# Transformer block in fp32 on one core: both halves of the attention scores issued in one run in slot 0

## What was changed

In the steady step, `scores` of both halves are issued in slot 0, before query units 1 and 2 (before: half 0 in slot 1, half 1 in slot 2); half 1 waits for the rotation of unit 0. DVE does gates 0 and 1 and then four maxima in slot 0, ahead of the rotation of unit 1 (before: gate 0 and gate 1 in slots 0 and 1, two maxima in slot 1 and two in slot 2). The exponentials on ACT move up by a slot, and the copy of the first latent group stands behind the first two groups of block 3 and not behind the first half of block 2. The third probability transpose goes into bank[1] and not into bank[3]: it now waits for a copy of the first one, and no longer for gate 4. `attend`'s results and the waits on gates move with the banks. The first `gate_up` chunk of a tile starts with the high half of x2t and takes the low half last. In `last`, both halves of the scores run together, the second shift stands ahead of the first sums, the copies of the probabilities come earlier, and the feed-forward chunks are spread differently between the attention pieces; `down` of five chunks goes ahead of the first x2 transpose.

```diff
--- before.py
+++ after.py
@@ -169,19 +169,19 @@
         fold_banks = [by_bank[:, 3:5], by_bank[:, 6:8]]
         f_bank = [bank[0], bank[1], bank[1], bank[2], bank[3], bank[0]]
         s_bank = [bank[2], bank[3], bank[4], bank[0]]
-        p_bank = [bank[1], bank[4], bank[3], bank[4]]
-        c_bank = [bank[2], bank[1], bank[0], bank[3]]
+        p_bank = [bank[1], bank[4], bank[1], bank[4]]
+        c_bank = [bank[2], bank[3], bank[0], bank[1]]
         o_bank = [bank[2], bank[4]]
         d_bank = [bank[0], bank[4]]
         x2_bank, x_bank, kv_bank = [bank[1]], bank[2], bank[3]
 
-        f_last = {NT - 2: [q_ps[0], q_ps[1], bank[1], lat_ps, bank[1], q_ps[1]],
-                  NT - 1: [bank[3], bank[1], lat_ps, bank[4], bank[0], q_ps[0]]}
+        f_last = {NT - 2: [q_ps[0], bank[1], lat_ps, bank[1], lat_ps, bank[1]],
+                  NT - 1: [bank[2], bank[3], bank[1], bank[4], bank[0], lat_ps]}
         p_last = {NT - 1: [bank[2], bank[3], bank[4], bank[0]]}
         c_last = {NT - 1: [q_ps[1], q_ps[0], bank[2], bank[3]]}
         o_last = {NT - 1: [bank[4], bank[0]]}
-        d_last = {NT - 2: [q_ps[0], q_ps[1]], NT - 1: [q_ps[1], bank[2]]}
-        x2_last = {NT - 1: [bank[2]]}
+        d_last = {NT - 2: [q_ps[1], q_ps[0]], NT - 1: [bank[2], bank[3]]}
+        x2_last = {NT - 1: [lat_ps]}
 
         def of_tile(banks, last_banks, tile, n=0):
 
@@ -671,20 +671,18 @@
                         for i in range(5, len(ffn_parts)):
                             check_ffn(i)
                     if n == 4 and attention:
-                        exp(u, 2, range(BLK))
+                        exp(u, 3, range(2))
                         copy_latent(t, 0)
-                        exp(u, 2, range(BLK, 2 * BLK))
-                    if n == 5 and attention:
-                        exp(u, 3)
+                        exp(u, 3, range(2, 2 * BLK))
                     if 5 <= n <= 6 and attention:
                         copy_prob_t(u, n - 5)
                     if n == 11 and more:
                         copy_xt(t + 1)
-                    if n == 3 and attention:
+                    if n == 2 and attention:
                         exp(u, 1)
                     if n == 6 and ending:
+                        tanh(v, 5)
                         high_hidden(v, 4)
-                        tanh(v, 5)
                     if n in (4, 7, 10) and not (n == 4 and attention or peeled(t, 0)):
                         copy_latent(t, n // QC - 1)
                     if n == 7 and attention:
@@ -692,9 +690,10 @@
                         copy_ctx(u, 0)
                         copy_prob_t(u, 3)
                         copy_ctx(u, 1)
-                    if 1 <= n <= 2 and ending:
-                        high_hidden(v, n - 1)
-                    if n == 2 and attention:
+                    if n == 1 and ending:
+                        high_hidden(v, 0)
+                        high_hidden(v, 1)
+                    if n == 1 and attention:
                         exp(u, 0)
                     if 4 <= n <= 5 and ending:
                         high_hidden(v, n - 2)
@@ -706,6 +705,8 @@
                         tanh(v, 1)
                     if 3 <= n <= 5 and ending:
                         tanh(v, n - 1)
+                    if n == 3 and attention:
+                        exp(u, 2)
                     if n == 8 and attention:
                         copy_ctx(u, 2)
                         copy_ctx(u, 3)
@@ -746,29 +747,29 @@
                 copy_latent(u, GROUPS - 1)
                 tanh(v, 0)
                 high_hidden(v, 0)
+                for s in range(SUBS):
+                    begin_y(v, s)
                 exp_even(u, 0)
                 exp_shifted(0)
                 tanh(v, 1)
                 exp_even(u, 1)
+                exp_shifted(1)
                 copy_prob_t(u, 0)
+                copy_prob_t(u, 1)
                 high_hidden(v, 1)
                 tanh(v, 2)
-                exp_shifted(1)
+                copy_ctx(u, 0)
+                copy_prob_t(u, 2)
+                copy_ctx(u, 1)
+                copy_prob_t(u, 3)
+                high_hidden(v, 2)
                 tanh(v, 3)
-                copy_prob_t(u, 1)
-                high_hidden(v, 2)
+                copy_ctx(u, 2)
+                copy_ctx(u, 3)
                 tanh(v, 4)
-                copy_ctx(u, 0)
-                copy_ctx(u, 1)
-                copy_prob_t(u, 2)
                 high_hidden(v, 3)
-                copy_prob_t(u, 3)
                 tanh(v, 5)
                 high_hidden(v, 4)
-                for s in range(SUBS):
-                    begin_y(v, s)
-                copy_ctx(u, 2)
-                copy_ctx(u, 3)
                 high_hidden(v, 5)
                 copy_x2t(u)
                 for j in range(HC):
@@ -977,11 +978,12 @@
                     if n == 11 and more:
                         split_xt(t + 1)
                     rope(t, n)
-                    if n < 2 and ending:
-                        gate(v, n)
-                    if 1 <= n <= 2 and attention:
-                        maxima(u, 2 * n - 2)
-                        maxima(u, 2 * n - 1)
+                    if n == 0 and ending:
+                        gate(v, 0)
+                        gate(v, 1)
+                    if n == 0 and attention:
+                        for c in range(TB):
+                            maxima(u, c)
                     if 2 <= n <= 3 and attention:
                         inverses(u, n - 2)
                     if n == 3 and ending:
@@ -990,8 +992,11 @@
                         inverses(u, 2)
                     if n == 5 and attention:
                         inverses(u, 3)
-                    if 4 <= n <= 6 and ending:
-                        gate(v, n - 1)
+                    if n == 4 and ending:
+                        gate(v, 3)
+                    if n == 6 and ending:
+                        gate(v, 4)
+                        gate(v, 5)
                     if n == 7 and attention:
                         split_ctx(u, 0)
                         split_ctx(u, 1)
@@ -1033,26 +1038,27 @@
                 shift(u, 0)
                 maxima(u, 2)
                 maxima(u, 3)
+                shift(u, 1)
                 sums(u, 0)
                 inverses(u, 0)
                 inverses(u, 1)
-                shift(u, 1)
                 gate(v, 1)
-                gate(v, 2)
                 sums(u, 1)
                 inverses(u, 2)
                 inverses(u, 3)
-                gate(v, 3)
-                gate(v, 4)
+                gate(v, 2)
                 split_ctx(u, 0)
                 split_ctx(u, 1)
-                gate(v, 5)
+                gate(v, 3)
                 split_ctx(u, 2)
                 split_ctx(u, 3)
+                gate(v, 4)
+                residual(u, 0, True)
+                gate(v, 5)
+                norm2(u, 0)
+                residual(u, 1, True)
                 low_rest(v)
-                for s in range(SUBS):
-                    residual(u, s, True)
-                    norm2(u, s)
+                norm2(u, 1)
                 scale_down(v, 0)
                 split_x2t(u)
                 scale_down(v, 1)
@@ -1205,8 +1211,8 @@
                     pe.wait_ge(gate_done, HC * (u - 1) + 3)
                 if b == 1 and not last:
                     pe.wait_ge(exp_done, TB * u + 4)
-                if b == 2 and ending and not last:
-                    pe.wait_ge(gate_done, HC * (u - 1) + 5)
+                if b == 2 and not last:
+                    pe.wait_ge(prob_t_ready, TB * u + 1)
                 for i in range(BLK):
                     cols = slice(i * P, (i + 1) * P)
                     mm = pe.transpose(of_tile(p_bank, p_last, u, b)[:, cols], prob[:, b, cols], ident[:])
@@ -1216,7 +1222,7 @@
 
                 pe.wait_ge(prob_t_ready, TB * u + 2 * s + 2)
                 if ending and not last:
-                    pe.wait_ge(gate_done, HC * (u - 1) + 4 + 2 * s)
+                    pe.wait_ge(gate_done, HC * (u - 1) + 5 + s)
                 pe.sem_inc(attend_begun, 1)
                 for b in (2 * s, 2 * s + 1):
                     for quarter in range(2):
@@ -1245,8 +1251,10 @@
 
             def gate_up(v, j, whole, last=False):
 
-                if j == 0:
+                if j == 0 and last:
                     pe.wait_ge(x2t_ready, v + 1)
+                if j == 0 and not last:
+                    pe.wait_ge(x2t_hi, v + 1)
                 if j == 2 and not last:
                     pe.wait_ge(gate_done, HC * v + 2)
                 if j == 3 and not last:
@@ -1256,7 +1264,12 @@
                 parts = [(j * P, 0)] if j == HFULL else [(j * P, 0), (HID + HREST + j * P, TILE)]
                 for at, col in parts:
                     steps = [(k, ws, xs) for k in range(KX) for ws, xs in THREE if not (whole and ws == LO)]
+                    low_behind = j == 0 and col == 0 and not last
```

(33 more changed lines are left out.)

## The program it belongs to

```python
def xattn(hidden_q, kv_c):                       # H=16 heads, K=128, D_CQ=192, D_C=64, R=64
    q_hk  = (hidden_q @ Wq.T).reshape(B, S, H, K)
    q_big = rope(einsum('bshk,hkq->bshq', q_hk, w_kc_q))
    kv_r  = rope(kv_c)
    q_r   = einsum('bshq,hqr->bhsr', q_big, W_qr)
    k_r   = einsum('bld,hdr->bhlr', kv_r, W_kr)
    attn  = softmax(einsum('bhsr,bhlr->bhsl', q_r, k_r))
    ctx_c = einsum('bhsl,bld->bhsd', attn, kv_r)
    ctx   = einsum('bhsd,hkd->bhsk', ctx_c, w_kc_kv) ...
    return ctx @ Wo.T
def ffn(x):                                      # HID=704, weights (int - 128) * scale
    return down(silu(gate(x)) * up(x))
x = x + xattn(layernorm(x), ctx_512)
x = x + ffn(layernorm(x))
```

## Where the time went without the edit

| | |
|---|---|
| time before, median of 3 runs | 423.9 us (422.42 to 424.57) |
| the profiled execution | 423.44 us, span 421.6 us |
| PE busy | 394.4 us, 94% |
| DVE busy | 297.2 us, 70% |
| ACT busy | 205.8 us, 49% |
| POOL busy | 223.0 us, 53% |
| PE busy in the stretch 190 to 233 us (one step) | 42.06 of 43 us |
| PE busy in the stretch 277 to 320 us (one step) | 42.05 of 43 us |
| PE busy in the stretch 363 to 421 us | 47.51 of 58 us, granted clock 0.94 |
| PE waiting for `gate` (DVE L922) at the probability transposes (L1212) | 5.7 us in 6 waits, longest 1.0 us |
| PE waiting at `gate_up` (L1260) for the low half of x2t (DVE L911) | 2.0 us in 2 waits, longest 1.4 us |

### Profiler output for the unedited kernel

One profiled execution on the slowest core, in us unless ns is written; L12 is line 12 of the kernel. 1 busy time (PEld: TensorE's weight loads), 2 busy tenths in 40 slices (PEclk: granted clock), 3 DMA queues, 4 the chain that ended last, 5 costly groups with the idle time before them and its releaser, 6 DMA issues.

```text
span 421.6 us, 12270 instructions
## 1 busy us (share of the span) xinstructions
PE 394.4 (94%) x4549; PEld 348.3 (83%) x4549; DVE 297.2 (70%) x661; ACT 205.8 (49%) x781; POOL 223.0 (53%) x224
## 2 busy tenths in 40 slices
PE   7999979899999999999999999999999999996985
PEld 6888767797879898898979988898979887975784
DVE  3569946586868876687768777687678686767554
ACT  3249629403862259413951267423950376328514
POOL 1259637343773458535763568335853578343324
PEclk9999989999999999999999999999999999999799
DMA  8995031102100031002200130002200110011000
GB/s 290 334 290 173 17 77 46 36 20 59 49 26 20 24 108 29 25 25 72 59 25 19 37 87 25 25 25 81 56 25 22 44 57 23 22 39 38 2 27 28
DMA packets 34111, 26.21 MB, mean 62 GB/s; under 512 B 12064, under 2 KB 33440, under 8 KB 34080
## 3 DMA queue, kind: packets, MB, share of 16 engines
q1 hardware_dynamic: 27936, 20.47, 16.7%
q10 hardware_dynamic: 6144, 5.32, 4.4%
HBM read 15.28 MB, written 2.10 MB: 41 GB/s over the span
## 4 chain that ended last, share of the span: by engine, by line
PE 57%; ACT 22%; DVE 12%; issue 6%; POOL 2%; SPq 1%; DMA 0%; POOLq 0%; ACTq 0%; DVEq 0%
PE banks L1144 18%; ACT prob L551 16%; PE banks L1234 10%; PE banks L1167 8%; PE banks L1260 4%; PE banks L1275 4%; PE banks L1225 4%; PE banks L1212 2%; DVE rowmax L860 2%; PE banks L1086 2%; DVE tanh_g L919 2%; ACT tanh_g L593 2%; DVE qsin L832 2%; DVE tanh_g L922 2%; PE banks L1385 1%
## 5 line engine op out<-in xcount | busy, mean ns | idle before, releaser
L1144 PE MATMUL banks<-xt,a_w 128*128 128x256 f32 x1152 | 159.8, 288 | 2.6 <-DVE a_w L941 1.6
L1144 PEld LDWEIGHTS banks<-xt,a_w 128*128 128x128 f32 x1152 | 143.6, 190 | 8.8 <-issue 3.6
L447 POOL TENSOR_TENSOR q_long<-q_long,qsin 128x512 f32<-128x512 f32 x64 | 83.2, 1300 | 105.3 <-DVE qsin L832 105.3
L551 ACT ACTIVATE prob<-banks,rowmax 128x64 f32<-128x64 f32 x224 | 69.1, 408 | 9.2 <-DVE rowmax L860 9.2
L534 ACT ACTIVATE latent<-banks 128x512 f32<-128x512 f32 (+1 forms) x39 | 20.4, 544 | 96.4 <-PE banks L1167 96.4
L832 DVE TENSOR_TENSOR qsin<-banks,ropeq 128x512 f32<-128x512 f32 x96 | 65.3, 680 | 0.0
L831 DVE TENSOR_TENSOR q_long<-banks,ropeq 128x512 f32<-128x512 f32 x64 | 43.8, 685 | 26.2 <-PE banks L1144 25.3
L551 ACT ACTIVATION_READ_ACCUMULATOR prob<-banks,rowmax 128x1 f32 x224 | 61.1, 302 | 0.0
L447 POOL TENSOR_TENSOR q_mixed<-q_mixed,qsin 128x512 f32<-128x512 f32 x32 | 41.0, 1281 | 30.5 <-DVE qsin L832 30.3
L1260 PE MATMUL banks<-x2t,gu_w 128*128 128x256 f32 x352 | 52.2, 292 | 3.4 <-DVE x2t L911 2.0
L1260 PEld LDWEIGHTS banks<-x2t,gu_w 128*128 128x128 f32 x352 | 45.0, 191 | 10.2 <-issue 5.0
(11 more groups left out here) (94 smaller groups left out, 533.3 us busy)
## 6 DMA issues: line engine op xcount, KB each, us to landing
q_short<-q_mixed SPq DMA_DIRECT2D x256, 32.0 KB, 1.9
xn<-in_x SPq DMA_DIRECT2D x8, 256.0 KB, 3.0
wq_in<-in_wq SPq DMA_DIRECT2D x8, 256.0 KB, 6.7
wq_in<-in_wo_t ACTq DMA_DIRECT2D x4, 512.0 KB, 5.2
xres<-in_x SPq DMA_DIRECT2D x8, 256.0 KB, 2.6
out_y<-y SPq DMA_DIRECT2D x16, 128.0 KB, 1.7
wkcq_in<-in_w_kc_q SPq DMA_DIRECT2D x8, 192.0 KB, 6.5
gu_in<-in_gate_up_t ACTq DMA_DIRECT2D x2, 704.0 KB, 7.8
```

What stands on the lines that cost most here:

```text
L447: pool.tensor_tensor(q, q, qsin[:, n % 2, :], ALU.add).then_inc(q_summed, 1)
L551: last = act.activation(prob[:, b, cols], s_bank[2 * (b // 2) + g % 2][:, at:at + S], ACT.Exp, bias=rowmax[:, b, g:g + 1], accum_out=rowsu ...
L1144: mm = pe.matmul(q_ps[n % 2][:, half * TILE:(half + 1) * TILE], a_w[:, ws, k, g, kind, half, :], xt[:, xs, k, :], start=(i == 0), stop=(i ...
```

## A guess before measuring

The prediction took PE to bound the kernel where the change acts. From 423.9 us it took 1.5 (six steps), 0.9 (ending) and 0.2 (x2t), giving 421.3 us, range 418.3 to 424.4.

## Timing with the edit

The edit saved 1.1% of the run time.

| | before | changed |
|---|---|---|
| median of 11 runs each | 424.31 us (422.23 to 426.36) | 418.85 us (416.77 to 422.32) |
| ratio, 95% interval | | 0.9894 (0.986 to 0.9927) |
| profiled execution: time, span | 423.44, 421.6 us | 418.85, 417.0 us |
| PE busy | 394.4 us | 392.4 us |
| chain that ended last: PE / ACT | 57% / 22% | 78% / 2% |

The account below looks back on a forecast made before the run.

Parts of the forecast that it names:

- The wait of 0.93 us removed: PE's stall before the third probability transpose, waiting for gate 4 in the same bank, goes: 0.93 us per step.
- A new stall of 0.5 us at unit 3 from four maxima ahead of a rotation: Steady step: DVE's four maxima delay the rotation of unit 1, so PE stalls some 0.5 us before unit 3.
- 0.2 us at unit 5 for the later latent copy: Steady step: first latent group's copy, behind more exponentials, comes 0.3 us later, a PE stall of 0.2 us at unit 5.
- 0.2 us in all for the earlier start on x2t: Earlier use of x2t gains 0.2 us, counted once in the sum for the kernel.
- The sum per step: 0.93 - 0.5 - 0.2 leaves a gain of 0.25 us per step, 1.5 us over six steps.
- The 43 us that the prediction called a step: A step of 43 us has PE busy for 42.06 us, so PE bounds the kernel there.
- The ending, 0.9 us: Ending: the final gate_up run at 407.88 hangs on the attention chain; a gain of 0.9 us.
- The longer wait ahead of the first transpose: Ending: PE waits longer than 1.83 us before the first transpose, as a gate_up chunk moved behind it.

## Afterwards

### Why the time fell by twice what was forecast

**Main cause.** PE no longer stands in front of the third probability transpose of each steady step, a wait of 0.93 us in the profile that was worth 1.10 us. The steady step fell from 46.46 to 45.09 us, and steps 3 to 7 from 231.97 to 225.25 us; this is more than the whole difference of the two spans (421.6 and 417.0 us). Before, PE stood there for gate 4 (the gating of feed-forward chunk 4 on DVE), since the transpose wrote the bank out of which gate 4 read. Gate 4 was late because its tanh stood behind the exponentials in ACT's queue. Rows of the kernel before:

```profile
211.30 0.41 ACT L551 ACTIVATION_READ_ACCUMULATOR prob<-banks,rowmax 128x1 f32 x1
...
212.18 0.69 ACT L593 ACTIVATE tanh_g<-banks,half_gate 128x256 f32<-128x256 f32 x1
...
213.36 0.48 DVE L922 SCALAR_TENSOR_TENSOR tanh_g<-tanh_g,scale_h,banks 128x256 f32<-128x256 f32 x1
```

PE went on at 213.89, right behind the gate. The Trainium skill ("PSUM — Partial Sum Buffer", section "Engine vs sequencer instructions") has the queues of ScalarE and VectorE as strict first in, first out, and matmuls starting in program order; the trace agrees, tanh 4 starting at 212.18 behind exponentials and copies.

The change cuts this chain in two places: the transpose uses another bank, and ACT starts and ends about 2 us earlier. Each place alone was tried. The new bank alone in the old kernel gave a step of 45.76 us and the kernel 418.96 us (ratio 0.9889, 0.9835 to 0.9942): the wait at the transpose was gone, but PE then waited 0.38 us for a rotation that stood behind gate 4 on DVE. All the rest without the new bank gave a step of 45.46 us, of which 0.2 us is the early start on x2t, and 0.78 of the 1.10 us at the transpose were gone. Together they give 45.09. They remove the same wait, so the gains overlap.

**The wait of 0.93 us removed.** Forecast to go as a whole. Right, and a little too small: measured from the step's first instructions, the third transpose came 1.10 us earlier relative to the group ahead of it (from 1.65 to 0.55 us behind the start of the last gate_up chunk: 212.24 to 213.89, and 212.18 to 212.73). So the idle time shown was 0.17 us less than the stop. The Trainium skill ("Perfetto Trace Analysis", section "Summary: the profiler window per engine type") calls TensorE's reported end an estimate; the difference of 0.93 and 1.10 us fits this.

**A new stall of 0.5 us at unit 3 from four maxima ahead of a rotation.** Wrong, and this is the step that cost the forecast most. Against the kernel before nothing was lost there: the gate_up chunk behind unit 3 came 12.05 us after the step began (202.40 - 190.35) against 12.28 before (202.49 - 190.21), the same 0.23 us earlier that had been gained by the end of the step's first gate_up chunk.

Two things were off. The forecast itself had unit 3 start only 0.2 us later than before, so by its own figures the step lost 0.2 us and not the 0.5 us that it charged. And the rotation was forecast from about 199.9 to 201.2, while it ran from 199.53 to 200.81: the maxima started at 197.12 and took 2.48 us for four, in place of 197.3 and twice 1.28. Unit 3 began at 200.87 with a stop of 0.17 us in front of its weight loads. Even this stop is not owed to the maxima. With two of them moved behind the rotation, DVE waited 1.12 us for unit 1, the rotation ended 3.02 us behind the start of the units as in the changed kernel, the stop was 0.16 us, and the step took 45.12 to 45.16 us against 45.07 to 45.12. The scores in one run had moved unit 1 back by 2 us (from 195.66 to 197.79), and four maxima just filled the time until its data came.

**0.2 us at unit 5 for the later latent copy.** Too pessimistic, 0.05 us was lost: the copy ended at 207.47 against 207.50 before, counted from a step start 0.14 us later. The exponentials in front of it had started 2 us earlier and only tanh 2 came between.

**0.2 us in all for the earlier start on x2t.** Undersized: it is 0.2 us in each step. With the first gate_up chunk waiting for both halves of x2t again, steps took 45.28 to 45.30 us against 45.07 to 45.12.

**The sum per step.** Forecast 0.93 - 0.5 - 0.2, which is 0.23 us and was put at 0.25; measured 1.37: 0.23 at the first gate_up chunk, 1.10 at the transpose, 0.07 behind it, 0.05 lost at unit 5 and none at unit 3; 0.02 us more lie between these points. Over steps 3 to 7 that is 6.7 us. The 43 us that the prediction called a step were a stretch of the timeline; a step took 46.46 us.

**The ending, 0.9 us.** Right. With the ending of before put back in the changed kernel, it took 41.58 us against 40.67, both with 3.4 us at the lower clock. The longer wait ahead of the first transpose came as forecast (1.83 to 2.69 us) and was made up for later.

**What was not forecast: step 1 gives part of it back.** Step 1, which has attention and no feed-forward work, took 45.59 us against 44.01 before, 42.77 in the changed kernel with the scores and maxima of this step in the old slots, and 41.17 in the kernel before with the new banks alone. Three things add up.

First, the scores directly follow the latent projection, and PE stands 0.80 us for the latent copy. All five kernels with early scores in this step have the hole, and no other has it, so it belongs to the change.

Second, PE stands later for the transfers of q_short: 2.29 us in the changed kernel, 1.66 to 2.04 us in the other four with early scores here, 1.28 us before, and not at all in the two kernels with 42.77 and 41.17 us. In the six that have the wait, a packet of 16 KB of an instruction queue was in flight among these transfers. In the two others it started at 75.75 and 75.84 us, when the last transfer was about to land (75.91) or had landed (74.65). That the packet slows the transfers was not tested, and how much of this wait belongs to the change is open.

Third, the granted clock was 0.50, the lower of the two levels (1.2 GHz), from 58.4 to 65.2 us in the changed kernel, behind a wait of 2.28 us for a transfer. It fell before the change too (57.3 to 60.7 us), and with the new banks alone it stayed at 1.00 behind the same wait of 2.38 us; what decides between them is open. The clock is not the whole loss: with two of the four maxima moved behind the rotation of unit 1 it was 1.00 throughout step 1 as well, and the step took 43.69 us against the 41.17.

Step 1 is why, in these two profiles, the whole change spans no less than the new banks alone (417.0 and 417.1 us), although its steady steps are 3.2 us shorter in sum (225.25 against 228.49) and its ending 1.3 us.

**The outcome.** 418.85 us lies near the lower end of the range given (418.3 to 424.4), and 5.5 us below the kernel before where 2.6 were forecast. The direction and the main wait were right; the costs set against it were not.

### What to carry to other kernels

When work is moved ahead of an instruction on an in-order engine, compare it with the moment at which that instruction's data will come in the new order, not in the old one: work that fills an idle stretch is free. Charge a new stall with what it adds to the time until the next piece starts, against the old order. A wait on a shared buffer has a chain behind it, and cutting any link of it (another bank, or earlier work on the late engine) can take most of it, so price the parts one at a time before adding them. Add up a change by cutting both profiles at the same instructions of each step, and look at the first steps apart, where a filler may be missing.

### What the runs showed of the hardware

- Time behind the last matmul was 4.02 to 4.08 us in four profiles and 5.82 to 6.01 us in the other four, whatever the kernel. A single pair of runs can differ by 1.9 us from the last stores alone.
- Step 2, the first that runs the feed-forward code, is 1.2 to 3.2 us longer than a steady step in all eight profiles (47.68 against 46.47 us before, 48.32 against 45.46 in the changed kernel with the old banks). In five of the six with early scores in this step, though not in the changed kernel's own, PE stood 1.2 to 1.5 us within the 128 matmuls of the scores with nothing that the profile names as the cause. The DMA record has a packet of 8 KB of the instruction queue q14 starting 0.16 to 0.18 us into each of these five holes (107.06 us, with the hole from 106.90 to 108.32, in the changed kernel with the old ending). In the changed kernel's own profile it started at 107.72, behind the scores (105.25 to 107.46). The Trainium skill ("Runtime: NRT & Kernel Launch", section "Instruction fetch mechanics") says that a taken branch out of the loaded window has to fetch its target before going on. Step 2 is entered by a branch, and the packets fit; no run here takes the branch away, so that it is the cause is not shown.
- The same 24 matmuls of two query units in step 1 took 3.12 us at the granted clock of 1.00 (the kernel with two of the maxima behind the rotation of unit 1), and 5.14 us where the granted clock was 0.50 for all but their last 0.5 us (the kernel whose first gate_up chunk waits for both halves of x2t; the clock fell in a wait of 2.41 us for a transfer, and holes of 0.81 and 0.68 us followed).
- For the wait of 1.28 to 2.29 us ahead of a latent projection in step 1 the profile names no cause ("issue"), but the landing times do: in all six profiles that have it PE went on 0.09 us behind the last of eight transfers of q_short. A hole called "issue" can be a wait for a transfer.
